# Pairwise feature products: the first tile's transposes as a pass of the main loop, first loads in parts, the last pairs by another queue

## What was changed

- TensorE's loop has one round more. Its first pass (`w == 0`) skips all but the end of the body, where the `p == 0` branch transposes tile 0; the last pass (`w == supers + 1`) is empty. The straight code for tile 0 is gone.
- Tile 0 is loaded in four parts, one for each unit of transposes, and tile 1 in two.
- The pairs of the first three supers are stored by GpSimd in two pieces, of 120 and of 8 partitions. In front of each piece is a small transfer of 5 or 4 partitions of 2 x 4 elements.
- The pairs of the last super are stored by SyncE.
- After the last tile, VectorE and ScalarE each copy one of the two 26-partition blocks of the last half.

Eight slots stay. Cut to its core (in full, semaphores are counted from other bases):

```diff
+        def pairs_out(s):
+            dst = out[bass.ds(s * P * SUPER, P * SUPER)].rearrange("(t b) n -> t b n", b=GROUP)
+            return dst[:, :, flat:flat + n_pairs]
+
...
         def _(sp):
             def load(t):
+                if t >= slots:
+                    sp.wait_ge(tr_filled, filled(tr_fill(t - slots, units - 1)))
+                    sp.wait_ge(x_stored[t % slots], 16 * (t // slots))
                 sp.dma_start(tile_x[t % slots][:], rows(x, t)).then_inc(x_loaded[t % slots], 16)
 
             def store(t):
-                if t == 0:
-                    for h in range(2):
-                        sp.wait_ge(first_half[h], 16)
-                else:
-                    sp.wait_ge(x_loaded[t % slots], 16 * (t // slots) + (0 if t % slots == 0 else 16))
+                sp.wait_ge(x_loaded[t % slots], 16 * (t // slots + 1))
+                for part in {0: tile0_part, 1: [tile1_half]}.get(t, []):
+                    sp.wait_ge(part, 16)
                 dst = rows(out, t)[:, 0:flat].rearrange("p (f d) -> p f d", f=feats)
                 sp.dma_start(dst, tile_x[t % slots][:]).then_inc(x_stored[t % slots], 16)
 
-            for h in range(2):
-                f0, f1 = half_cut[h], half_cut[h + 1]
-                sp.dma_start(tile_x[0][:, f0:f1, :], x[0:P, f0:f1, :]).then_inc(first_half[h], 16)
-            for t in range(1, slots):
+            for u, landed in enumerate([x_loaded[0]] + tile0_part):
+                f0, f1 = tr_cut[u], tr_cut[u + 1]
+                sp.dma_start(tile_x[0][:, f0:f1, :], x[0:P, f0:f1, :]).then_inc(landed, 16)
+            for h, landed in enumerate((x_loaded[1], tile1_half)):
+                f0, f1 = tr_cut[2 * h], tr_cut[2 * h + 2]
...
-                    sp.wait_ge(x_stored[t % slots], 16 * (t // slots + 1))
                     load(t + slots)
             for t in range(tiles - slots, tiles):
                 store(t)
-            for s in range(min(2, supers)):
-                sp.wait_ge(pairs_stored[s], 16 * ((supers - s + 1) // 2))
+            for u in (units - 2, units - 1):
+                wait_fill_copied(sp, turn_fill(supers - 1, u))
+            sp.dma_start(pairs_out(supers - 1), pairs[(supers - 1) % 2][:]).then_inc(last_pairs_stored, 16)
             for s in range(slots):
-                sp.wait_ge(x_stored[s], 16 * ((tiles - s + slots - 1) // slots))
+                sp.wait_ge(x_stored[s], 16 * rounds)
+            for s in range(2):
+                sp.wait_ge(pairs_stored[s], 32 * (supers // 2 - s))
+            sp.wait_ge(steered, 16 * 2 * (supers - 1))
+            sp.wait_ge(last_pairs_stored, 16)
 
...
+            def steer(n, count):
+
+                pool.dma_start(steer_to[0:count, n, :, 0:4], x[0:count, 0:2, 0:4]).then_inc(steered, 16)
+
+            def store_pairs(s, p0, p1):
+                pool.dma_start(pairs_out(s)[p0:p1], pairs[s % 2][p0:p1]).then_inc(pairs_stored[s % 2], 16)
+
+
+
+            most = P - P // 16
+            for s in range(supers - 1):
+                steer(2 * s, FIRST_ENGINE)
                 for u in (units - 2, units - 1):
                     wait_fill_copied(pool, turn_fill(s, u))
-                dst = out[bass.ds(s * P * SUPER, P * SUPER)].rearrange("(t b) n -> t b n", b=GROUP)
-                pool.dma_start(dst[:, :, flat:flat + n_pairs], pairs[s % 2][:]).then_inc(pairs_stored[s % 2], 16)
+                store_pairs(s, 0, most)
+                steer(2 * s + 1, 9 - FIRST_ENGINE)
+                store_pairs(s, most, P)
 
...
+            def transpose_from(slot, m, g, r, w):
+
                 for u in (2 * g, 2 * g + 1):
-                    transpose_unit(slot, u, units + pass_fill(m, u), i)
-
-            def gram_products(m, g, i):
+
+                    if u == 0:
+                        pe.wait_ge(x_loaded[slot], 16 * r + (0 if slot > SUPER else 16))
+                    elif slot == 0:
+                        pe.wait_ge(tile0_part[u - 1], 16)
+                    elif slot == 1 and u == 2:
+                        pe.wait_ge(tile1_half, 16)
+                    transpose_unit(slot, u, units + pass_fill(m, u), w)
+
+            def transpose_next(m, g, r, p, w):
+
+                with pe.If(p == 0):
+                    transpose_from((SUPER + m + 1) % slots, m, g, r, w)
+                with pe.Else():
+                    transpose_from(m + 1, m, g, r, w)
+
...
+            def turn(first_fill, w, last=False):
+
                 for g in range(gram_units):
-                    pe.wait_ge(gram_copied[g], SUPER * s + SUPER + 1)
+                    if last and g == gram_units - 1:
+                        pe.wait_ge(last_copied, 2)
+                    else:
+                        pe.wait_ge(gram_copied[g], SUPER * w + 1)
                 for u in range(units):
                     fill = first_fill + u
...
+            for s in range(2):
+                pe.sem_inc(tr_copied[s], fills)
             pe.wait_ge(consts_ready, 1)
-            for u in range(units):
-                pe.wait_ge(first_half[u // 2], 16)
-                transpose_unit(0, u, u)
-            with pe.Fori(0, rounds) as r:
+            with pe.Fori(0, rounds + 1) as r:
                 with pe.Fori(0, 2) as p:
-                    i = r * 2 + p
-                    for m in range(SUPER):
+                    w = r * 2 + p
+
+                    with pe.If(w != supers + 1):
+                        with pe.If(w != 0):
+                            for m in range(SUPER - 1):
+                                for g in range(gram_units):
+                                    transpose_next(m, g, r, p, w)
+                                    if m == 0 and g == 0:
+                                        with pe.If(w == 1):
+
+                                            for s in range(2):
+                                                pe.sem_inc(tr_copied[s], 2 * units // 2)
+                                        with pe.Else():
+                                            turn(units + 2, w)
+                                    gram_products(m, g, w)
                         for g in range(gram_units):
-                            with pe.If(p == 0):
-                                transpose_next(m + 1, m, g, r, i)
-                            with pe.Else():
-                                if m + 1 < SUPER:
-                                    transpose_next(SUPER + m + 1, m, g, r, i)
-                                else:
-                                    with pe.If(r == 0):
-                                        transpose_next(0, m, g, r, i)
-                            if m == 0 and g == 0:
-                                with pe.If(i == 0):
-
-                                    for s in range(2):
-                                        pe.sem_inc(tr_copied[s], 2 * units // 2)
-                                with pe.Else():
-                                    turn(units + 2, i, i - 1)
-                            gram_products(m, g, i)
-            turn(turn_fill(supers - 1, 0), 0, supers - 1)
+                            with pe.If(w != supers):
+                                transpose_next(SUPER - 1, g, r, p, w)
+                            with pe.If(w != 0):
+                                gram_products(SUPER - 1, g, w)
+            turn(turn_fill(supers - 1, 0), supers + 1, last=True)
 
...
+            def copy_last_blocks(t, u):
+
+                t0 = (t % SUPER) * groups + u * gram_unit
+                if u == me:
+                    eng.wait_ge(gram_filled, gram_units * t + u + 1)
+                    copy(gram[0:used, t0:t0 + gram_unit, :],
+                         gram_ps[u][0:used, :, firsts:half_cols]).then_inc(block_copied[u], 1)
+                eng.wait_ge(block_copied[u], t + 1)
+                p0 = HALF_ROW * me
+                copy(gram[p0:p0 + firsts, t0:t0 + gram_unit, :],
+                     gram_ps[u][p0:p0 + firsts, :, 0:firsts]).then_inc(last_copied, 1)
+
             def copy_blocks(t, u):
+                if t == tiles - 1 and u == gram_units - 1:
+                    copy_last_blocks(t, u)
+                    return
                 if u != me:
                     return
                 eng.wait_ge(gram_filled, gram_units * t + u + 1)
```

More of the change, by code:

```diff
@@ L15 @@
 X_SLOTS = 8
+FIRST_ENGINE = 5
 def build(nc, x, out):
@@ L40, in build @@
     tr_cut = [(feats * u + units - 1) // units for u in range(units + 1)]
-    half_cut = [0, tr_cut[units // 2], feats]
     turn_cut = [(firsts * u + units - 1) // units for u in range(units + 1)]
@@ L55, in build @@
         gram = sb("gram", [used, SUPER * groups, firsts])
+        steer_to = sb("steer_to", [16, 2 * supers, 2, 8])
         pairs = [sb(f"pairs{s}", [P, GROUP, n_pairs]) for s in range(2)]
@@ L62, in build @@
         consts_ready = sem("consts_ready")
-        first_half = [sem(f"first_half{h}") for h in range(2)]
+        tile0_part = [sem(f"tile0_part{u}") for u in range(1, units)]
+        tile1_half = sem("tile1_half")
```

(97 more changed lines are left out.)

## The program it belongs to

```python
def reference(embeddings):                      # (2048, 27, 128) float32
    _TRIU_I, _TRIU_J = np.triu_indices(27, k=1)
    B = embeddings.shape[0]
    interactions = jnp.einsum('bfd,bgd->bfg', embeddings, embeddings)
    flat_interactions = interactions[:, _TRIU_I, _TRIU_J]
    flat_embeddings = embeddings.reshape(B, -1)
    return jnp.concatenate([flat_embeddings, flat_interactions], axis=1)
```

## The kernel as it stood

| What | Before |
|---|---|
| median of 3 runs (lowest to highest) | 154.04 us (153.82 to 154.08) |
| the profiled execution: its time, its span | 154.02 us, 152.2 us |
| TensorE busy | 126.0 us (83% of the span) |
| VectorE, ScalarE busy | 73.6 us, 70.3 us |
| moved by DMA | 59.62 MB, mean 392 GB/s |
| DMA share, 60 to 140 us / 140 to 146 / 146 to 152.2 | 1.00 to 1.02 / 0.39 / 0.35 |
| chain that ended last: TensorE, "issue", DMA | 76%, 7%, 6% |

### Profiler output for the unedited kernel

One profiled execution on the slowest core, in us unless ns is written; L12 is line 12 of the kernel. 1 busy time (PEld: TensorE's weight loads), 2 busy tenths in 40 slices (PEclk: granted clock), 3 DMA queues, 4 the chain that ended last, 5 costly groups with the idle time before them and its releaser, 6 DMA issues.

```text
span 152.2 us, 5811 instructions
## 1 busy us (share of the span) xinstructions
PE 126.0 (83%) x2584; PEld 116.3 (76%) x2584; DVE 73.6 (48%) x178; ACT 70.3 (46%) x153; POOL 3.7 (2%) x10
## 2 busy tenths in 40 slices
PE   0569684977499899999998999999998999998620
PEld 0558674966499789999897899999988999988620
DVE  4042724337026367365564664746655656374320
ACT  3053351543163733745666437375565264744410
POOL 1000000000000002000000010000000100000010
PEclk9999999999659999999999999999999999999995
DMA  4999999999999999999999999999999999999313
GB/s 156 443 429 436 422 418 433 429 414 306 425 426 421 415 432 420 420 421 437 421 421 425 425 418 420 427 432 432 429 418 429 418 416 403 419 418 425 151 73 145
DMA packets 5529, 59.62 MB, mean 392 GB/s; under 512 B 592, under 2 KB 592, under 8 KB 1552
## 3 DMA queue, kind: packets, MB, share of 16 engines
q1 hardware_dynamic: 4752, 56.63, 89.3%
q0 software_dynamic: 768, 2.88, 4.9%
HBM read 28.31 MB, written 31.19 MB: 391 GB/s over the span
## 4 chain that ended last, share of the span: by engine, by line
PE 76%; issue 7%; DMA 6%; ACT 4%; DVE 2%; SPq 1%; POOLq 0%; DVEq 0%
PE gram_ps L179 37%; PE tr_ps L157 31%; PE tr_ps L192 7%; DMA tile_x<-in_x_dram 6%; DVE pairs L261 2%; ACT gram L244 2%; ACT gram L239 1%; ACT xT L230 1%; SPq L117 1%; POOLq L45 0%; DVEq L45 0%; DVEq L254 0%; POOLq L89 0%
## 5 line engine op out<-in xcount | busy, mean ns | idle before, releaser
L157 PE MATMUL tr_ps<-ident,tile_x 128*128 128x128 f32 x432 | 57.2, 286 | 10.3 <-DMA tile_x<-in_x_dram 6.9
L179 PE MATMUL gram_ps<-xT 128*53 128x52 f32 x2048 | 58.8, 216 | 6.3 <-issue 6.3
L179 PEld LDWEIGHTS gram_ps<-xT 128*53 128x53 f32 x2048 | 54.4, 131 | 11.8 <-issue 11.5
L157 PEld LDWEIGHTS tr_ps<-ident,tile_x 128*128 128x128 f32 x432 | 49.4, 146 | 12.8 <-issue 11.2
L230 ACT COPY xT<-tr_ps 128x512 f32<-128x512 f32 x64 | 39.4, 639 | 40.0 <-PE tr_ps L157 39.3
L230 DVE COPY xT<-tr_ps 128x384 f32<-128x384 f32 x64 | 34.5, 557 | 40.6 <-PE tr_ps L157 38.3
L239 DVE COPY gram<-gram_ps 117x416 f32<-117x416 f32 x16 | 9.5, 592 | 22.2 <-PE gram_ps L179 22.2
L239 ACT COPY gram<-gram_ps 117x416 f32<-117x416 f32 x16 | 8.1, 505 | 25.5 <-PE gram_ps L179 25.5
L244 DVE COPY gram<-gram_ps 26x416 f32<-26x416 f32 x32 | 18.7, 584 | 0.8
L192 PE MATMUL tr_ps<-ident,gram 117*128 117x117 f32 x104 | 14.0, 285 | 3.0 <-ACT gram L244 1.7
L244 ACT COPY gram<-gram_ps 26x416 f32<-26x416 f32 x32 | 15.9, 496 | 0.7
(11 more groups left out here) (1 smaller groups left out, 0.1 us busy)
## 6 DMA issues: line engine op xcount, KB each, us to landing
out_dram<-tile_x SPq DMA_DIRECT2D x16, 1728.0 KB, 35.8
tile_x<-in_x_dram SPq DMA_DIRECT2D x15, 1728.0 KB, 18.4
out_dram<-pairs POOLq DMA_DIRECT2D x4, 702.0 KB, 12.2
tile_x<-in_x_dram SPq DMA_DIRECT2D x1, 896.0 KB, 4.6
tile_x<-in_x_dram SPq DMA_DIRECT2D x1, 832.0 KB, 6.2
```

Of the source, the lines that this page charges most:

```text
L157: last = nc.tensor.transpose(tr_ps[fill % 2][:, half, f - f0, :], tile_x[slot][:, f, :], ident[:])
L179: last = nc.tensor.matmul(gram_ps[g][HALF_ROW * h:HALF_ROW * h + half_rows, q, 0:half_cols], two.rearrange("p b f -> p (b f)")[:, 1:HALF * ...
```

## A guess before measuring

The prediction took TensorE's chain of products and transposes to set the end. From 154.0 us it took 1.5 (head), 2 (first pass and clock) and 1.2 (tail), giving 149.3 us, range 146 to 152.5.

## Timing with the edit

Change in run time: +4.4%.

The changed kernel takes 162.30 us (median of 6 runs, 159.75 to 163.98), and the kernel before, run beside it, 154.03 us (153.82 to 154.43). It is slower: ratio 1.0444, interval 1.0379 to 1.0509.

What follows compares the result with a forecast made beforehand.

Steps and rivals of the forecast that it cites:

- the other side: Slower outcome: jumping to the loop's end and back adds two fetches of 2 to 3 us, about 155 us; chance 0.10.
- The clock: First pass: 14 transposes behind the longest stop, slowed by a lower granted clock, may speed up, worth up to 2 us.
- The head's other part: Kernel start: with tiles 0 and 1 loaded in parts, TensorE starts sooner and needn't await whole tiles; 1.5 us off.
- The tail: Kernel end: last block copies split over two engines, 0.5 us, and last store issued by SyncE, about 0.7 us.
- the give-back: Kernel end: if the chain gains more, final stores filling the DMA engines up to 140 us return part; no size.
- The 2 us that I booked to the pass: First time through the loop: fetching its end early removes the longest stop, 1 to 3 us; 2 us counted, clock included.

## Afterwards

### Why the prediction was wrong

I predicted 149.3 us, and the changed kernel takes 162.3 us, against 154.0 us before. **The main cause is the pass in front of the loop, in which the loop's end transposes tile 0: TensorE jumps to instructions that have yet to be fetched.** With tile 0's transposes put back into straight code and all other parts of the change kept, the kernel took 149.4 us; with the pass alone on the kernel before it took 165.7 us. So the pass costs about 12 us, on the kernel before (165.7 against 153.9 us) as in the company of the other parts (162.3 against 149.4 us). The branches alone don't cost this: at the loop's start in later rounds, where no block of instructions is moved, the changed kernel's TensorE stopped for 0.64 and 0.90 us (at 89.41 and 120.52 us).

- By the Trainium skill (Runtime: NRT & Kernel Launch, section Instruction fetch mechanics), a taken branch whose target isn't in the window that has been fetched forces a fetch before execution goes on. The trace agrees (the stop of 3.94 us behind the jump). The same section of the Trainium skill says that crossing a block's boundary is mostly hidden. Here, with the DMA engines full, it was not: in the kernel before TensorE stopped for 3.21 us in the middle of 64 products that stand in order in its program.
- *The price that I gave to the other side.* I saw the way in which it could turn slower, "two fetches more, of 2 to 3 us each", and priced it at 155 us with a chance of one in ten. The number of blocks was four more, not two, and one came in about 6 us while loads and stores filled the DMA engines. With the later loads held back, blocks came every 3 to 3.5 us and the second stop fell from 3.41 to 1.21 us (one run), while the first, beside tile 0's own loads, stayed (4.39 us). From this I estimate that about half of the time between two blocks is waiting beside data. The stops of the kernel before, 1 to 3 us long with a block every 6 to 8 us, didn't show the price; I take it that TensorE there had code to run during most of a fetch, which was not tested.
- *The clock.* That the slow stretch "may as well fall elsewhere" came true. In the changed kernel the granted clock was 0.67 at 20 to 25 us and 0.70 at 30 to 35 us, after the stops of 2.80 and 2.67 us; 14 transposes took 3.24 us there, at the lower of the two levels (1.2 GHz), against 1.68 us at 2.4 GHz. Behind the stop of 2.70 us at 48.12 it stayed at 1.00. Before, it was 0.50 at 40 to 45 us, behind the stop of 3.21 us. The slowed pieces cost about 3.2 us (2.71 and 3.24 for 1.68, 2.33 for 1.71) where they had cost about 2.8 us.
- *The head's other part had the right size, but only half of its reason held.* I counted 1.5 us for the loads in parts. With straight code kept, TensorE began tile 1 at 10.31 instead of 11.71 us: 1.4 us. The quarters of tile 0 let it start 0.94 us sooner, but it was done with tile 0 only 0.2 us sooner (10.07 against 10.28 us); the gain is the wait for tile 1, which went from 1.43 to 0.23 us with the halves.
- *The tail was right in the changed kernel, and was not earned in the faster one.* I counted 1.2 us. In the changed kernel the stretch behind the last products went from 11.99 to 10.56 us: 1.4 us. With straight code, where TensorE is done 12.7 us sooner, it was 11.76 us. The last store was issued 5.49 us behind the last products in both, 0.9 us sooner than before (6.39 us), but with straight code the tiles' stores still filled the DMA engines then, and it took 5.8 us to land instead of 4.6. That is the give-back that the prediction named.
- That the sum of 149.3 us agrees with the 149.4 us of the kernel without the pass is luck. The 2 us that I booked to the pass came without it, and more: the first round had shorter stops (6.0 us against 8.1 us) and a shorter stretch at the lower clock (1.5 us lost against 2.8 us). Of the tail's 1.2 us, 0.2 us came. Why the stops and the slow stretch were shorter was not tested.

### What to carry to other kernels

A jump in a program is priced by the code that has to be fetched for it: here it brought four blocks more and cost about 12 us, while the DMA engines were full. Before code is moved to save instructions, look for "issue" in the chain and for the instruction packets in the DMA view: which stretch runs without them, and what would come to stand in its place. Straight code at the front of a program may be longer and still be cheaper, as here, where it ran for 17 us without a fetch.

### What the runs showed that I had not expected

- Instruction blocks came about one in 6 us while the DMA share was 1.00, and one in 3 to 3.5 us on empty DMA engines, though the packet itself took about 1 us in both.
- The kernels with the pass scatter: 159.75 to 163.98 us and 164.13 to 166.87 us, where the kernel before and the one with straight code stay within 0.6 us. That this is due to the fetches is likely, as they stand beside a changing load, but it was not shown.
- Holding back the loads of tile 1 and all later ones until 15.22 us cost nothing here (160.65 us in one run). The first turn began 2.2 us sooner than in the changed kernel (58.49 against 60.73 us), and 1.8 us of that were given back behind the last products (12.32 against 10.56 us), where the later stores were still under way.
